# Attention and expert layer: three ScalarE reorderings inside the head-group pass

### What is the reference?

```python
xn = layernorm(x)                                   # x: (2, 512, 512)
x = x + attention(xn, wq, wk, wv, wo) + ffn(xn, W_gate, b_gate, W_e, b_e)
# attention: 32 query heads, 8 key/value heads, head size 128, causal, window of 64 keys
q, k, v = heads(xn @ wq.T), heads(xn @ wk.T), heads(xn @ wv.T)
o = softmax(mask(q @ k.T / sqrt(128))) @ v
attn = o @ wo.T
# ffn: 8 experts of 512 x 512, the two best of each token
top = top_k(xn @ W_gate + b_gate, 2)
ffn = mean over top of relu(xn @ W_e[e] + b_e[e])
```

### Which lines change?

Three places of ScalarE's order in passes 0 to 6 change; no instruction is added or taken away. In step 2, the two copies that join the halves of the second tile's rows come ahead of the two that join unit 1's probabilities. In step 3, the query item's copy comes ahead of the exponential. The third tile's two weight copies leave the end of step 4 and come right behind the exponential of step 5, ahead of step 5's item and join.

```diff
-                ahead = int(s in OUT_AHEAD)
+                ahead = int(s in OUT_AHEAD or s == 3)
                 for half, i in mine[:ahead]:
                     item(g, half, i)
...
                     nc.scalar.activation(pr[:, s % 2, :, :], pr[:, s % 2, :, :], ACT.Exp).then_inc(p_exp, 1)
+                if s == 5:
+                    act.wait_ge(y_mm, tile(g, 2))
+                    for name in ("e2a", "e2b"):
+                        hi(name, arrived(g, name, last))
...
                     for name in ("e1a", "e1b"):
                         hi(name, arrived(g, name, last))
+                    rows_joined(g, 1, last)
                     p_joined(g, 1)
-                if tile_at(JOIN_STEP, s, last) is not None:
+                if s > 2 and tile_at(JOIN_STEP, s, last) is not None:
                     rows_joined(g, JOIN_STEP[s], last)
...
                 if s != 2 and 2 <= s <= T + 1:
                     heads_hi(g, s - 2)
-                if s == 4:
-                    act.wait_ge(y_mm, tile(g, 2))
-                    for name in ("e2a", "e2b"):
-                        hi(name, arrived(g, name, last))
```

### What did one profiled run look like?

The page is one execution under the profiler, slowest core; times in us unless marked ns, Lnnn a source line. Parts: engine busy times, 40 slices in busy tenths (PEclk is TensorE's granted clock), DMA queues, the critical chain, the costliest instruction groups (busy, mean ns, idle before and its releaser), DMA issues.

```text
span 660.6 us, 9846 instructions
## 1 busy us (share of the span) xinstructions
PE 644.4 (98%) x3164; PEld 539.3 (82%) x3164; DVE 377.3 (57%) x774; ACT 382.9 (58%) x638; POOL 300.4 (45%) x279
## 2 busy tenths in 40 slices
PE   8999999899999999999999999999999999999997
PEld 8888887688888887788878888788888887788885
DVE  6623168543777267743877278744876286732553
ACT  4661277644775466834774367745774377646752
POOL 3272167420954165621854067423863086424533
PEclk9999999799999999999999999999999999999999
DMA  8554859545795469645885569535985569534444
GB/s 295 200 208 177 224 147 206 128 86 173 167 230 109 115 177 207 158 85 173 199 198 111 134 185 234 123 65 188 233 181 107 169 147 240 109 74 158 101 118 153
DMA packets 129860, 107.23 MB, mean 162 GB/s; under 512 B 88241, under 2 KB 103601, under 8 KB 129841
## 3 DMA queue, kind: packets, MB, share of 16 engines
q1 hardware_dynamic: 124064, 92.58, 52.3%
q0 software_dynamic: 5776, 14.42, 11.0%
HBM read 69.23 MB, written 17.04 MB: 131 GB/s over the span
## 4 chain that ended last, share of the span: by engine, by line
PE 61%; issue 12%; DMA 7%; DVE 7%; ACT 6%; POOL 5%; SPq 2%; POOLq 0%; ACTq 0%; DVEq 0%
PE p_item L1210 21%; PE p_out L1348 11%; PE p_item L1255 6%; DMA stage<-in_we 5%; PE p_out L1354 5%; PE p_o L1365 5%; PE p_scores L1405 3%; PE p_y L1210 3%; DMA pT_planes<-p_planes 2%; POOL w_e_lo L511 2%; PE p_scores L1441 1%; DVE p_planes L1126 1%; ACT pT L767 1%; PE p_item L1271 1%; ACT ring L796 1%
## 5 line engine op out<-in xcount | busy, mean ns | idle before, releaser
L511 POOL TENSOR_TENSOR w_e_lo<-stage,w_e_hi 128x1024 fp32r<-128x1024 f32 x46 | 110.3, 2434 | 158.9 <-ACT w_e_hi L648 158.9
L1210 PE MATMUL p_item<-xT_hi,w_q_hi 128*128 128x512 f32 x256 | 108.0, 422 | 0.0
L1210 PE MATMUL p_item<-xT_hi,w_q_lo 128*128 128x512 f32 x256 | 100.8, 394 | 0.0
L1210 PE MATMUL p_item<-xT_lo,w_q_hi 128*128 128x512 f32 x256 | 100.3, 392 | 0.0
L1348 PE MATMUL p_out<-w_o_hi,oT_hi 128*128 128x512 f32 x252 | 99.2, 394 | 0.2
L1348 PE MATMUL p_out<-w_o_lo,oT_hi 128*128 128x512 f32 x252 | 98.2, 390 | 0.0
L1063 DVE TENSOR_TENSOR acc<-p_out,acc 128x512 f32<-128x512 f32 x63 | 43.2, 686 | 87.5 <-PE p_out L1354 87.5
L1365 PE MATMUL p_o<-pT,v 128*128 128x256 f32 x256 | 67.3, 385 | 5.9 <-ACT pT L769 5.9
L1354 PE MATMUL p_out<-w_o_hi,oT_lo 128*128 128x512 f32 x252 | 67.6, 390 | 0.0
L517 POOL TENSOR_TENSOR carry<-iota_e 128x1 f32<-128x1 f32 x69 | 17.6, 255 | 108.8 <-ACT y L822 61.9
L1405 PEld LDWEIGHTS p_scores<-kT,qT 128*128 128x128 f32 x448 | 59.0, 194 | 8.7 <-issue 5.1
(11 more groups left out here) (202 smaller groups left out, 1315.6 us busy)
## 6 DMA issues: line engine op xcount, KB each, us to landing
stage<-in_we SPq DMA_DIRECT2D x46, 512.0 KB, 4.5
stage<-in_wq SPq DMA_DIRECT2D x16, 512.0 KB, 5.8
stage<-in_wo SPq DMA_DIRECT2D x16, 512.0 KB, 7.7
be_b<-in_be SPq DMA_DIRECT2D x23, 256.0 KB, 3.7
v_rows<-qT SPq DMA_DIRECT2D x16, 256.0 KB, 2.1
v<-v_rows SPq DMA_DIRECT2D x16, 256.0 KB, 3.5
y_rows<-y POOLq DMA_DIRECT2D x3, 768.0 KB, 6.2
acc<-in_x SPq DMA_DIRECT2D x8, 256.0 KB, 9.0
```

The source lines that it names most:

```text
L511: nc.gpsimd.tensor_tensor(lo_ap, staged(name), F(hi_ap), ALU.subtract).then_inc(w_split, 1)
L1210: ins = nc.tensor.matmul(out_ap, a, b, start=(n == 1), stop=(n == 3 * len(terms)))
```

### What were the times without the change?

| | before |
|---|---|
| median of 3 runs | 656.6 us (656.39 to 660.66) |
| profiled execution, its time / its span | 662.7 us / 660.6 us |
| TensorE (PE) busy | 644.4 us, 98% |
| ScalarE (ACT) busy | 382.9 us, 58% |
| VectorE (DVE) busy | 377.3 us, 57% |
| GpSimd (POOL) busy | 300.4 us, 45% |
| granted TensorE clock, mean | 0.994 |

### What was expected?

TensorE, busy 98% of the span, was taken to bound the kernel, so only its waits on ScalarE count. Sum: 656.6 + 8 + 0.7 - 3 = 662.3 us; likeliest put at 660.5 us, range 655 to 664.5.

### What happened to the run time?

The edit hardly moved the run time (+0.37%).

| | before | after |
|---|---|---|
| median of 20 runs | 656.86 us (655.95 to 664.1) | 660.38 us (659.29 to 662.71) |
| profiled execution, its time / its span | 662.7 / 660.6 us | 660.72 / 658.6 us |
| TensorE busy | 644.4 us | 641.5 us |
| ScalarE busy | 382.9 us | 382.9 us |
| granted TensorE clock, mean | 0.994 | 1.0 |

The changed kernel takes 1.0037 times as long as the one before, 95% interval 1.0021 to 1.0053: about 2.4 us longer by the ratio and 3.5 us by the medians. It also repeats itself better: 3.4 us between its fastest and slowest run, against 8.2 us before. One trap is that the two profiled executions stand the other way round. The profiled execution of the kernel before was one of its slow ones, 6 us over its median.

What follows compares the result with a forecast made beforehand.

Steps and rivals of the forecast that it cites:

- the likeliest case: Whole kernel: 660.5 us, set below the summed 662.3 us because the waits saved may be more than 3 us.
- the forecast's own sum: Whole kernel: 656.6 us median, plus 8 and 0.7 us lost, minus 3 us won, giving 662.3 us.
- The loss: Step 5: rows about 1.15 us later delay VectorE's sum and TensorE's output product, about 1.1 us a pass, 8 us together.
- The step 3 term: Step 3: the exponential comes 0.5 us later, which may add 0.1 us a pass, 0.7 us in the sum.
- The gain: TensorE's waits on ScalarE before value products and scores: an ordinary run probably holds only about 3 us to remove.
- the 9.4 us in the profile: TensorE's removable waits on ScalarE in the profiled execution: 5.9 us before the value products, 3.5 us before the scores.
- the 3.5 us before the scores: TensorE's profiled waits before the scores, mostly cleared by rows joined first in step 2 and query item first in step 3.

### Why was the prediction right?

The forecast was 660.5 us with a range of 655 to 664.5 us, most likely within 1% and on the slower side. The kernel takes 660.38 us against 656.86 us before, ratio 1.0037 (1.0021 to 1.0053). Direction and mechanism were right; that the likeliest case lies within 0.2 us of the median is luck, for it was put 1.8 us under the forecast's own sum without a figure, and the sum's gain was only about half of what came.

**Main cause.** The third tile's two weight copies, 2 us of ScalarE, stand ahead of step 5's item, join and rows. VectorE's sum into acc waits behind those rows, and TensorE's next output product waits for that sum: 1.29 us in each of passes 1 to 6 and 1.51 us in pass 0, 9.3 us together. With that part of the change alone the kernel took 659.59 us; with it taken back and the other two parts kept, 657.28 us, no different from before (ratio 1.0003, 0.999 to 1.0016). With the same copies placed behind the rows and the heads of the same step, and everything else as in the change, it took 650.50 us, and the wait was gone. Place within the step, not the step itself, is the cost: 9.9 us by the medians (9.3 us by the ratios) between two kernels that differ in nothing else.

**That TensorE bounds the kernel, and only its waits matter: right.** ScalarE did the same 382.9 us of work before and after, and each time followed TensorE's waits. The page "Trainium Architecture — The Big Picture" of the Trainium skill says, under "Inside one NeuronCore", that every engine runs its own instruction stream and that they meet only through semaphores. The traces here agree: copies on ScalarE whose order had no dependence on each other moved TensorE by 1.29 us a pass, through VectorE's order.

**The loss: the mechanism was right, its size nearly.** The forecast had the exponential 0.85 us earlier and all behind it 1.15 us later, hence about 1.1 us a pass, and 0.1 us a pass more from step 3's later exponential. To measure both, take the last block of the output product that precedes them in the second pass. In the kernel before it started at 194.41 us:

```profile
194.41 1.07 PE L1354 MATMUL p_out<-w_o_hi,oT_lo 128*128 128x512 f32 x4
```

In the changed kernel it started at 191.49 us:

```profile
191.49 1.07 PE L1355 MATMUL p_out<-w_o_hi,oT_lo 128*128 128x512 f32 x4
```

Counted from there, the exponential of step 5 came 0.85 us earlier (195.23 us before, 191.46 us after), the high part of the rows 1.07 us later (198.24 and 196.39 us), and so did the next output product (200.23 and 198.38 us). The counted wait, 1.29 us, is longer than that because TensorE came to it 0.2 us sooner: with the probabilities no longer late, step 5's scores started 1.77 us after that block and not 1.97 us. The step 3 term is 0.2 us and not 0.1 us: the second tile's product and what follows it take 3.06 us where they took 2.86 us. So a pass grew by 1.07 + 0.2 us, which is the 1.29 us from 72.24 us to 73.53 us within 0.02 us; seven make 9.0 us, where the sum had 8.7 us. That the comparison with the copies behind the heads gives more, 9.9 us, has one reason in this: the kernel before already lost about 0.2 us a pass in front of that output product, which started 3.04 us after the items' first matmul (197.19 us), against 2.86 us there, although the profile counts no wait.

**The gain: its size was off.** The sum put the removed waits at 3 us: the 9.4 us in the profile, less the 6.1 us by which the profiled execution exceeded the median of 656.6 us; it also said that it might be more. With 9.0 us lost and 2.4 us (by the ratio) to 3.5 us (by the medians) measured, some 5.5 to 6.6 us must have been won. The term that was mis-sized is this one, and the step that failed is to take all of those 6.1 us for waits. Part of them was clock. Behind TensorE's longest wait the granted clock was at half, and from the value product to the next output product 7.44 us passed (120.69 to 128.13 us):

```profile
120.69 2.08 PE L1365 MATMUL p_o<-pT,v 128*128 128x256 f32 x4 [2.91 <-ACT pT L769]
...
128.13 0.39 PE L1348 MATMUL p_out<-w_o_hi,oT_hi 128*128 128x512 f32 x1
```

The same stretch of the second pass, at full clock, took 4.82 us (195.41 to 200.23 us). With these 2.6 us taken off the 6.1 us, the same subtraction would have given about 5.9 us; that is an estimate from these rows, and it fits. With the gain at 5.9 us and the loss as forecast the sum would have been 659.4 us. The plain sum, 662.3 us, was too high for this reason. The gain comes from the weight copies leaving step 4, where they stood ahead of the probabilities and waited for a transfer: with the copies in step 4 the kernel took 657.28 us, with them behind the rows and the heads of step 5 650.50 us, 6.8 us less.

**The two other parts: worth nothing together.** The forecast gave them most of the 3.5 us before the scores. That wait did go. But step 3's part costs 0.2 us in each pass, and in pass 0 the value products wait 0.39 us more because the rows now come ahead of the probabilities of step 2. Together they measured at a ratio of 1.0003. With the weight copies moved and these two parts left out, the wait before the scores was 0.9 us in the profiled execution, so most of the 3.5 us was missing there without them. How much of it an ordinary execution of the kernel before holds was not recorded, and neither part was run alone, so the split of the two parts into gain and cost stays open.

**What was not foreseen.** That the sum is not the only one that waits for the late block. With VectorE's sum brought ahead of the rows the time stayed at 659.49 us: the wait on the sum was replaced by 0.55 us on the high part of the heads and 0.35 us, one step later, on the weights' low part, which GpSimd computes after a gather that needs the same join.

### What carries over to other kernels?

When work is moved on an engine that is not the bottleneck, list what stands behind its new place and follow each item to the bottleneck engine, through the fixed orders of the engines between: here a slack of nothing (a sum that ended at 200.18 us for a product that started at 200.23 us) told the loss before it was run. A copy whose input may be late and whose result is needed late belongs behind everything of the step that others wait for, neither ahead of the probabilities (step 4) nor ahead of the join (step 5). A profiled execution above the median overstates what can be won. What its lower clock cost can be read from the trace and taken off first (2.6 of 6 us here); how many of the waits an ordinary execution holds can't be read from that one trace.

### What did the runs show of the hardware?

A wait of TensorE can cost more than its length. In the profiled execution of the kernel before TensorE idled 2.91 us in pass 0 (117.8 to 120.7 us), and the granted clock fell to half, 1.2 GHz, at 119.8 us, before it resumed. Stretches of one microsecond (columns: start and end, length, then busy time and instructions of PE, PEld, DVE, ACT and POOL, then the granted clock, the DMA share and GB/s):

```profile
118.00:119.00 1.00, 0.00 (x0) 0.00 (x0) 0.00 (x0) 0.86 (x1) 0.00 (x0) 1.00 1.20 351
119.00:120.00 1.00, 0.00 (x0) 0.00 (x0) 0.00 (x0) 0.97 (x3) 0.00 (x0) 0.91 1.17 223
120.00:121.00 1.00, 0.32 (x1) 0.32 (x2) 0.00 (x0) 1.00 (x3) 0.00 (x0) 0.50 0.41 72
...
126.00:127.00 1.00, 1.00 (x5) 0.82 (x4) 0.96 (x3) 0.09 (x1) 1.00 (x1) 0.68 0.78 83
127.00:128.00 1.00, 1.00 (x6) 0.82 (x5) 0.65 (x2) 0.29 (x1) 1.00 (x2) 1.00 0.78 227
```

The clock stayed at half until about 126.6 us. Pass 0 took 79.46 us there and 73.99 us in the kernel without this wait, the one with the weight copies behind the heads: 5.5 us more, about as much as the wait, 2.91 us, and the 2.6 us that the stretch behind it took longer. With the two reorderings of steps 2 and 3 alone, an idle stretch of 1.80 us at the same place was followed by half the clock too (0.50 from 121 to 123 us, some 3.4 us in all), and pass 0 took 77.47 us. The seven waits of 1.29 to 1.51 us of the changed kernel left the clock at 1.00, and so did one of 1.68 us with the weight copies alone moved. Why the clock fell with the one and not with the others is not shown.

That the lower clock belongs to the copies in step 4 is also seen without traces, by each run's mean granted clock. It was 0.996 or 0.997 in 7 of the 21 runs of the kernel before beside the experiments (median 657.7 us, against 656.8 us for the other 14) and in 3 of the 10 with steps 2 and 3 alone changed; the one of these that was profiled is the execution with 3.4 us at half clock. In the 40 runs of the four kernels that have the copies in step 5 it was never under 0.998. So, where an execution of the kernel before lost its clock, a share of what the change won is clock, and the forecast had not counted it.
